# Layer-1 attention of a two-layer model: packed bf16 matmuls with DRAM scratch against VectorE products with positions on the free axis

## The chip, the cores and the metric

The kernel runs on one core of one Trainium2 chip. The metric is the device time of one execution in microseconds (us). One core has TensorE (PE in the rows; PEld is its weight load), VectorE (DVE), ScalarE (ACT), GpSimd (POOL) and SyncE (SP, which issues most of the DMAs). Each engine runs its own instruction stream in order; semaphores tie the streams together.

## What is computed

Two layers over x of shape (16, 512, 128), float32. Each layer normalises x over its features and adds an attention part and a feed-forward part. Layer 0 is causal attention of 16 heads over the 512 positions, and a gated recurrence over the 16 batches. Layer 1 is the attention that is changed here, and a mixture of 8 experts. The attention of layer 1 runs over the first axis: each of the 512 positions is a problem of its own, with T = 16 tokens, 16 heads of 8 features and tables of relative positions for keys and for values:

```python
q, k, v = ...                      # (512 * 16 heads, 16 tokens, 8 features)
rel_k = rel_k_table[clip(dist, -16, 16) + 16]
scores = einsum('nqd,nkd->nqk', q, k) + einsum('nqd,qkd->nqk', q, rel_k)
probs = softmax(scores)
attn = einsum('nqk,nkd->nqd', probs, v) + einsum('nqk,qkd->nqd', probs, rel_v)
out = einsum('tbe,fe->tbf', attn, out_w) + out_b
```

## The kernel before

The program is a sequence of blocks with a barrier of all engines between them. X (128 positions x 16 batches x 4 tiles x 128 features) stays in SBUF throughout; BIG is a work area of 96 KB per partition that each block carves anew.

1. Projections and recurrence of layer 0 (lines 235 to 446), one step per batch.
2. Attention of layer 0 (503 to 684): PE makes scores (L571 to L580), DVE takes row maxima (L658), PE makes transposed scores (L598, L604), ACT exponentiates (L635), PE multiplies by the values in four column strips of 32 (L615).
3. Output of layer 0, second normalisation, router logits (709 to 826), one step per batch of 4 tiles. DVE adds the output product to X (L815), adds the tanh part (L817) and normalises (helper `layer_norm`, L93 to L101); GpSimd adds a bias to X (L721), raises the variance to a power (L209) and copies the normalised tile (L730); PE makes the output product (L747), transposes (L758) and makes the logits (L763).
4. Routing and projections of layer 1 (874 to 1102). DVE sorts the tokens by expert (L967 to L1001, ending with `pos_ready`); GpSimd then scatters the 64 tiles of normalised tokens to DRAM (L1099). Beside that a loop of four steps makes Q and K (L1070), V (L1074) and the products of Q with the key table (L1083) on PE, and ACT and DVE split each of them into three bf16 parts (L945, L919, L1012 and so on), which SP writes to the DRAM scratch tensors `q1_parts`, `k1_parts` and `r1_parts`.
5. Attention of layer 1 (1166 to 1455): 32 groups (4 tiles of 32 positions x 8 pairs of heads), each loaded from the scratch. A block of 128 x 128 holds 8 positions x 16 tokens of one head; a mask leaves the 16 x 16 squares that belong to one position. Per group PE makes 16 such score blocks (L1256), DVE their maxima (L1389), SP places the maxima as extra rows of the operand, PE makes 16 transposed blocks (L1273), ACT exponentiates (L1340) and rounds to f16 (L1345), GpSimd takes the rest (L1234), PE multiplies both parts by the values (L1288), DVE evicts (L1398), PE sums the parts and adds the relative values (L1301), DVE normalises (L1444). The order is written out by hand: `skewed1` walks 32 units per loop step, and the stages of a unit stand 2, 16, 20, 22, 31 and 37 units later. A tail of 16 steps transposes (L1312), multiplies by `out_w` (L1319) and adds to X (L1453).
6. The experts (1491 to 1625): 72 blocks of 128 sorted tokens, then a gather by GpSimd (L1623) and the stores.

Blocks 4 and 5 work in 128-row tiles of positions and tokens, mostly in bf16 or f16 parts that together carry float32.

Of the kernel before, what the change touches and what calls it, by code (L numbers as in the profile page):

```python
# [7 lines left out]
F32 = mybir.dt.float32  # L8
# [7 lines left out]
P = 128  # L16
B = 16
# [87 lines left out]
def program(nc, a, out):  # L105
    with ExitStack() as ctx:
# [15 lines left out]
        q1_parts = nc.dram_tensor("q1_parts", [NST, 3, D, NBT * P], BF16, kind="Internal").ap()  # L122
        k1_parts = nc.dram_tensor("k1_parts", [NST, 3, D, NBT * P], BF16, kind="Internal").ap()
        r1_parts = nc.dram_tensor("r1_parts", [NST, 3, 2, P, NBT * P], BF16, kind="Internal").ap()
# [15 lines left out]
        attn_space = ExitStack()  # L140
        OT_all = sb(attn_space, "OT_all", [P, B, S])
        WC = sb(attn_space, "WC", [P, D])
# [547 lines left out]
        XB1 = BIG[:, 0, :].rearrange("p (k t s) -> p k t s", t=B, s=BS)  # L690
# [3 lines left out]
        carved[0] = B * S  # L694
        HS, XS, XT = carve([P, 2, 4, D]), carve([P, 2, 4, D]), carve([P, 2, S])
# [3 lines left out]
        r_ps, log_sb, xs_copied, c_dve, c_pool = (sem(n) for n in ("r_ps", "log_sb", "xs_copied", "c_dve", "c_pool"))  # L699
        xb1_ready = sem("xb1_ready")  # L700
# [3 lines left out]
        psCU = ps(pc, "psCU", [P, NST, D])  # L704

# [3 lines left out]
        with nc.Block() as block:  # L709
            @block.sync  # L710
            def _(sp):
                sp.dma_start(rw[:, :], a["router"]).then_inc(c_in, 16)
                sp.dma_start(ab_row[:, :], a["attn_bo"].to_broadcast([P, D])).then_inc(c_in, 16)

            @block.gpsimd
            def _(pool):
                pool.sem_inc(xs_copied, 2)
                pool.wait_ge(c_in, 32)

                def add_bias(n):  # L720
                    nc.gpsimd.tensor_tensor(b_tiles(X, n), b_tiles(X, n),  # L721
                                            ab_row[:, :].unsqueeze(1).to_broadcast([P, NST, D]), ALU.add).then_inc(c_pool, 1)
                add_bias(0)

                def body(b, s, last):
                    if not last:
# [4 lines left out]
                two_steps(pool, body)  # L731

            @block.tensor
            def _(pe):
                pe.wait_ge(c_in, 32)
# [3 lines left out]
                pe.sem_inc(xT_ps, 2)  # L739
                pe.sem_inc(y_ps, 2)  # L740
                pe.sem_inc(r_ps, 2)

                def output(n, s):

                    pe.wait_ge(x1_ready, n + 1)
# [356 lines left out]
        pr.close()  # L1102

# [597 lines left out]
```

## Time and profile before

| | us |
|---|---|
| runs of the kernel before | 2184.66, 2189.89, 2216.91 |
| median | 2189.89 |
| span of the profiled execution (first to last instruction) | 2251.3 |
| TensorE matmul busy, share of the span | 1538.2, 68% |
| VectorE | 1340.0, 60% |
| ScalarE | 969.4, 43% |
| GpSimd | 638.9, 28% |

The profiled execution has only its span as its own time, and that is longer than the runs without a profile. Busy time is the union of an engine's instructions; matmuls overlap, so that a mean duration times a count exceeds the busy time. PEclk is the granted TensorE clock as a share of 2.4 GHz: 1.00 is the upper of its two levels, 0.50 the lower one of 1.2 GHz, and a figure between them is a mean over a stretch.

### The profile page before, as it was taken

The numbers are of one execution on the slowest core, as the hardware profiler recorded it, in microseconds if no ns is written. First come the engines' busy times: TensorE is split into PE (matmuls) and PEld (weight loads), VectorE is DVE, ScalarE is ACT, GpSimd is POOL, SyncE is SP. The second block draws the span as 40 slices with busy tenths as digits, with TensorE's granted clock in tenths as the row PEclk, the third lists the DMA queues.
The fourth block names the chain that finished last, engine by engine and source line by source line (L and its number), as shares of the span: only waits on it lengthen the run. The fifth ranks groups of instructions, "written<-read, shape, count | busy, mean of one in ns | idle before, by whom it ended". The sixth has DMA issues, their size and how long they took to land. (4 is left out here: it accounts for less than half of the span.)

```text
span 2251.3 us, 48891 instructions
## 1 busy us (share of the span) xinstructions
PE 1538.2 (68%) x15966; PEld 1072.7 (48%) x15967; DVE 1340.0 (60%) x3035; ACT 969.4 (43%) x2015; POOL 638.9 (28%) x606
## 2 busy tenths in 40 slices
PE   5677646777777677775642472588988898688830
PEld 3333323333333333334532342588888898566620
DVE  5445456777677677765751476587777865344421
ACT  3334324555455455552221472365555655344310
POOL 2334300000000000003427202366656658000046
PEclk8878867898889889896555686698888968899975
DMA  5666742224223422310002355544444540311123
GB/s 173 170 182 166 191 123 71 54 54 99 59 54 65 94 54 54 73 40 7 0 24 86 127 205 136 90 78 77 82 74 82 88 74 8 96 45 47 45 60 103
DMA packets 124113, 191.77 MB, mean 85 GB/s; under 512 B 27728, under 2 KB 104272, under 8 KB 111568
## 3 DMA queue, kind: packets, MB, share of 16 engines
q1 hardware_dynamic: 119312, 176.83, 33.2%
q0 software_dynamic: 4096, 8.40, 1.3%
q10 hardware_dynamic: 576, 4.72, 0.5%
q8 instruction: 94, 1.54, 0.3%
q14 instruction: 35, 0.29, 0.0%
HBM read 99.43 MB, written 84.93 MB: 82 GB/s over the span
## 5 line engine op out<-in xcount | busy, mean ns | idle before, releaser
L658 DVE TENSOR_REDUCE NM<-psS 128x1 f32<-128x512 f32 (+3 forms) x1024 | 429.8, 472 | 185.7 <-PE psS L580 178.3
L635 ACT ACTIVATE BIG<-psST 128x512 f32<-128x512 f32 (+1 forms) x768 | 362.1, 523 | 374.4 <-PE psST L604 372.7
L1234 POOL TENSOR_TENSOR HX<-HX 128x512 f16<-128x512 f32 x256 | 301.7, 1182 | 208.2 <-ACT HX L1345 207.7
L571 PE MATMUL psS<-BIG 48*128 48x512 bf16 (+3 forms) x1024 | 164.7, 334 | 208.8 <-DMA BIG<-v_stack 98.6
L1340 ACT ACTIVATE HX<-psST 128x512 f32<-128x512 f32 x256 | 152.9, 597 | 245.6 <-PE psST L1273 244.3
L1389 DVE TENSOR_REDUCE NM<-psS 128x4 f32<-128x512 f32 x256 | 174.6, 684 | 120.7 <-PE psS L1256 119.9
L553 POOL TENSOR_TENSOR BIG<-BIG 128x128 f32<-128x128 f32 x64 | 26.1, 407 | 711.0 <-DVE BIG L676 711.0
L571 PEld LDWEIGHTS psS<-BIG 48*128 48x128 bf16 x1024 | 51.4, 97 | 340.5 <-DVE NM L658 205.2
L1288 PE MATMUL psO<-HX,VG 128*128 128x128 f16 x2048 | 181.8, 240 | 35.5 <-DVE HX L1398 34.5
L615 PE MATMUL psO<-BIG 128*32 128x512 f32 (+3 forms) x2048 | 191.0, 470 | 0.0
L1288 PEld LDWEIGHTS psO<-HX,VG 128*128 128x128 bf16 x2048 | 145.4, 109 | 42.9 <-DVE HX L1398 40.9
L1301 PE MATMUL psF<-RV,HX 128*128 128x18 f32 x1024 | 162.2, 286 | 1.0 <-DVE BIG L1444 1.0
L598 PE MATMUL psST<-BIG 50*128 50x512 bf16 (+3 forms) x1024 | 155.3, 324 | 10.7 <-DMA BIG<-NP 5.0
L1345 ACT CAST HX<-HX 128x512 f16<-128x512 f32 x256 | 156.2, 611 | 0.0
L1301 PEld LDWEIGHTS psF<-RV,HX 128*128 128x128 f32 x1024 | 155.0, 225 | 1.3 <-issue 1.1
L1256 PE MATMUL psS<-BIG 104*128 104x128 bf16 x1024 | 114.5, 244 | 56.7 <-DMA BIG<-r_parts 51.6
L1623 POOL DMA_INDIRECT HX<-sorted_y,pos x64 | 61.4, 960 | 264.7 <-DMA sorted_y<-BIG 245.5
L1273 PE MATMUL psST<-BIG 107*128 107x128 bf16 x1024 | 113.9, 241 | 16.8 <-DMA BIG<-NP 16.5
L1595 PE MATMUL psGU<-BIG 128*128 x288 | 105.4, 489 | 22.3 <-issue 19.1
L1256 PEld LDWEIGHTS psS<-BIG 104*128 104x128 bf16 x1024 | 88.5, 124 | 65.4 <-DMA BIG<-r_parts 46.4
L1533 DVE SCALAR_TENSOR_TENSOR BIG<-BIG,psGU 128x352 f32<-128x352 f32 x72 | 37.5, 521 | 132.2 <-ACT BIG L1564 132.2
L576 PE MATMUL psS<-BIG 64*128 64x128 bf16 x1024 | 113.7, 236 | 0.0
(176 smaller groups left out, 2983.9 us busy)
## 6 DMA issues: line engine op xcount, KB each, us to landing
v_stack<-OT_all SPq DMA_DIRECT2D x16, 1024.0 KB, 4.8
BIG<-v_stack SPq DMA_DIRECT2D x16, 1024.0 KB, 13.2
BIG<-q_stack SPq DMA_DIRECT2D x32, 384.0 KB, 5.9
BIG<-k_stack SPq DMA_DIRECT2D x32, 384.0 KB, 9.2
r_parts<-r SPq DMA_DIRECT2D x24, 512.0 KB, 3.6
BIG<-q_parts SPq DMA_DIRECT2D x192, 64.0 KB
BIG<-k_parts SPq DMA_DIRECT2D x192, 64.0 KB
BIG<-r_parts SPq DMA_DIRECT2D x32, 384.0 KB
```

The source lines that it names most:

```text
L571: nc.tensor.matmul(psS[:, (2 * u + ab) % 3, c0:c1], QS[r, s, 2 * g + hp, qb * P:(qb + 1) * P], KS[r, s, 2 * g + hp, 0:(qb + 1) * P], start ...
L598: nc.tensor.matmul(psST[:, (2 * v + ab) % 3, c0:c1], KS[r, s, 2 * g + hp, kb * P:(kb + 1) * P], QS[r, s, 2 * g + hp, q0:S], start=True, st ...
L615: ins = nc.tensor.matmul(psO[GW * h:GW * (h + 1), q0:S], VG[:, s, kb, HG * g + h, :], PR[:, (v - 1 + h // 2) % PRING, h % 2, c0:c1], start ...
L635: nc.scalar.activation(PR[:, v % PRING, ab, 0:w], psST[:, (2 * v + ab) % 3, 0:w], ACT.Exp)\
L658: ins = nc.vector.tensor_reduce(NM[:, g % 2, n:n + 1], psS[:, (2 * u + ab) % 3, c0:c0 + (qb + 1) * P], AX.X, ALU.max, negate=True)
L1234: nc.gpsimd.tensor_tensor(P21[:, v % RING, :], PR1[:, v % RING, :], P11[:, v % RING, :], ALU.subtract).then_inc(p21_done, 1)
L1256: ins = nc.tensor.matmul(psS1[:, u % 2, n * P:(n + 1) * P], QS1[0:MROW, g, h, k, :], KS1[0:MROW, g, h, k, :], start=True, stop=True)
L1288: ins = nc.tensor.matmul(psO1[:, v // 2 % 2, n * P:(n + 1) * P], VG1[:, g, k, 64 * h:64 * h + P], part[:, v % RING, n * P:(n + 1) * P], st ...
L1301: ins = nc.tensor.matmul(psF1[:, t, :], OS1[:, v // GU1 % 2, t].rearrange("p k s -> p (k s)"), RV1[:, t, :], start=True, stop=True)
L1340: nc.scalar.activation(PR1[:, v % RING, :], psST1[:, v % 2, :], ACT.Exp).then_inc(exp1_done, 1)
L1345: nc.scalar.copy(P11[:, v % RING, :], PR1[:, v % RING, :]).then_inc(p11_done, 1)
L1389: nc.vector.tensor_reduce(NM1[:, g % 2, h * NBT + 4 * c:h * NBT + 4 * c + 4], psS1[:, u % 2, :].rearrange("p (k s) -> p k s", k=4), AX.X, ...
```

## The change

Layer 0 and the experts stay as they are, with their lines moved up. Block 3 also makes Q, K and V of layer 1, with features on the partitions: `QT1`, `KT1` and `VT1` hold 128 features x 16 tokens x 512 positions each, in float32. Normalisation and tanh work in place in HX, and the copy by GpSimd goes. Blocks 4 and 5 become one block without DRAM scratch. Routing stays; the projections, the three-way splits, the packed score blocks and the tail go. The new attention:

- Scores. A set of products on DVE (L1008) is (K + key table) x Q for four query tokens and the keys at one distance c, rotated modulo 16; a set is cut into two instructions where the rotation wraps, as the table's entry then differs. The first half of the queries works in 64 sets of 4 x 256 positions, the second in 32 sets of 4 x 512. In each half 12 of 32 pairs of parity and distance wrap, so there are 88 and 44 instructions. PE adds the 8 features of each head with four matmuls of 32 columns each (L1101), and ACT copies (L921).
- Softmax over the 16 keys. Each half has two maxima and two sums on DVE (L1017: 256 positions x 16 keys, read with a step of 512 elements) and a reciprocal (L1022). For the first half GpSimd subtracts and multiplies, 16 instructions each (L908, L912); for the second DVE does it, in four each (L1064, L1074). ACT exponentiates 2048 elements at a time (L926).
- Weighted values. In 32 steps k of two sets each, PE spreads the probabilities of four queries over the features with four matmuls of 32 rows x 128 columns, into four PSUM banks (L1115); DVE multiplies by V plus the value table (L1054); GpSimd adds the two sets (L915, 2048 elements); PE multiplies the sum by `out_w` and accumulates over 8 steps (L1124). The spread of a set waits until DVE is done with the set before it, as there is one PSUM area for it. After each 8 steps ACT adds the bias (L950), PE transposes 16 tiles (L1135) and DVE adds to X (L1028).

```diff
@@ block 3
+                    for k in range(3):
+                        if n:
+                            pe.wait_ge(qkv_sb, 3 * n - 2 + k)
+                        nc.tensor.matmul(psP3[:, k, :], WP[:, k, :], flat(XT[:, n % 2]), start=True, stop=True)\
+                          .then_inc(qkv_ps, 1)
...
-                    wait_apart(pool, xs_ready, b + 1)
-                    nc.gpsimd.tensor_copy(b_tiles(HX, b), XS[:, s]).then_inc(xs_copied, 1)
@@ blocks 4 and 5, GpSimd
+                pool.wait_ge(max_ready, 2)
+                for c in range(B):
+                    nc.gpsimd.tensor_tensor(SC[0][:, c], SC[0][:, c], M1[0], ALU.subtract).then_inc(sub_ready, 1)
+                pool.wait_ge(recip_ready, 1)
+                for cc in range(HB):
+                    for c in (cc, cc + HB):
+                        nc.gpsimd.tensor_tensor(SC[0][:, c], SC[0][:, c], M1[0], ALU.mult).then_inc(p_ready, 1)
+                for k in range(NPV):
+                    pool.wait_ge(pv_ready, 2 * k + 2)
+                    nc.gpsimd.tensor_tensor(PV[:, k % 3, 0], PV[:, k % 3, 0], PV[:, k % 3, 1], ALU.add).then_inc(pv_added, 1)
@@ DVE, scores
+                            if u >= 2:
+                                dve.wait_ge(pq_used, u - 1)
...
+                            for i0, i1, k0, delta in runs(half, r, t % B):
+                                q0 = half * HB + r + 2 * i0
+                                ins = nc.vector.scalar_tensor_tensor((PQ0, PQ1)[half][:, r, i0:i1, :],
+                                                                     keys(KT1, k0, i1 - i0)[:, :, s],
+                                                                     relk1[:, delta + MAXREL:delta + MAXREL + 1],
+                                                                     keys(QT1, q0, i1 - i0)[:, :, s], ALU.add, ALU.mult)
+                            ins.then_inc(pq_ready, 1)
...
+                    nc.vector.tensor_reduce(M1[half][:, c], SC[half][:, :, c].rearrange("p c s -> p s c"), AX.X, op)\
+                      .then_inc(signal, 1)
@@ DVE, weighted values
+                        dve.wait_ge(spread_done, 2 * k + g + 1)
...
+                            ins = nc.vector.scalar_tensor_tensor(PV[:, k % 3, g, i0:i1, :], keys(VT1, k0, i1 - i0),
+                                                                 relv1[:, delta + MAXREL:delta + MAXREL + 1],
+                                                                 psA1[:, i0:i1, :], ALU.add, ALU.mult)
+                        ins.then_inc(pv_ready, 1)
@@ PE, weighted values
+                    pe.wait_ge(p_ready, 2 * (k % HB) + g + 1 if half == 0 else B + c // 4 + 1)
+                    if 2 * k + g:
+                        pe.wait_ge(pv_ready, 2 * k + g)
+                    for i in range(4):
+                        rows = slice(32 * i, 32 * i + 32)
+                        ins = nc.tensor.matmul(psA1[:, i, :], spread1[rows, r, :], SC[half][rows, c, :], start=True, stop=True)
+                    ins.then_inc(spread_done, 1)
...
+                for k in range(NPV):
+                    q, cc = k // HB, k % HB
+                    if cc == 4 and q:
+                        pe.wait_ge(x2_done, q)
+                    spread(k, 0)
+                    if k >= 2:
+                        summed(k - 2, 0, 2)
+                    spread(k, 1)
+                    if k >= 2:
+                        summed(k - 2, 2, 4)
+                    if cc == 3 and q:
+                        turned(q - 1, 2 * k + 2)
```

The stream of PE in the attention of layer 1, before: one unit of the loop and the start of the next (`psS` are scores, `psST` transposed scores, `psO` weighted values, `psF` summed parts).

```order
L1256 MATMUL psS<-BIG 128x128 x4
L1271 REGISTER_ALU
L1273 MATMUL psST<-BIG 128x128 x4
L1281 REGISTER_ALU
L1283 REGISTER_ALU
L1288 MATMUL psO<-HX,VG 128x128 x8
L1301 MATMUL psF<-RV,HX 128x18 x2
```

The stream of PE at the weighted values, now: the two spreads of each step k (into `psA`), each followed by half of the output product of step k - 2 (into `psY`; `WC` holds `out_w` there).

```order
L1115 MATMUL psA<-OT_all,spread 128x512 x4
L1124 MATMUL psY<-BIG,WC 128x512 x2
L1115 MATMUL psA<-OT_all,spread 128x512 x4
L1124 MATMUL psY<-BIG,WC 128x512 x2
L1115 MATMUL psA<-OT_all,spread 128x512 x4
L1124 MATMUL psY<-BIG,WC 128x512 x2
```

Six kinds of small matmuls per unit, each kind of another unit of the pipeline, became two kinds of 512 columns, of which the second lies between two spreads.

The stream of DVE, now, from the second half of the scores to the weighted values (`PQ` and `BIG` take products, `C` and `LOG` the maxima, sums and reciprocals, `OT_all` and `HX` hold the scores of the two halves).

```order
L1008 SCALAR_TENSOR_TENSOR BIG<-BIG,relk 128x2048 x9
L1017 TENSOR_REDUCE C<-OT_all 128x256 x2
L1022 RECIPROCAL C<-C 128x512
L1008 SCALAR_TENSOR_TENSOR BIG<-BIG,relk 128x2048 x8
L1054 SCALAR_TENSOR_TENSOR BIG<-BIG,relv,psA 128x2048 x4
L1017 TENSOR_REDUCE LOG<-HX 128x256
L1054 SCALAR_TENSOR_TENSOR BIG<-BIG,relv,psA 128x2048
L1054 SCALAR_TENSOR_TENSOR BIG<-BIG,relv,psA 128x1536
L1054 SCALAR_TENSOR_TENSOR BIG<-BIG,relv,psA 128x512
L1017 TENSOR_REDUCE LOG<-HX 128x256
```

The sums and the reciprocal of the first half stand ahead of the last eight products, and the softmax of the second half is laid between the weighted values of the first.

The stream of GpSimd from routing to the experts, now:

```order
L903 DMA sorted_x<-HX,pos 9216x128 x64
L908 TENSOR_TENSOR OT_all<-OT_all,C 128x512 x16
L912 TENSOR_TENSOR OT_all<-OT_all,C 128x512 x16
L915 TENSOR_TENSOR BIG<-BIG 128x2048 x32
```

The scatter, which stood in a block of its own beside the projections, is now followed in the same stream by work of the attention.

## Rows read from the trace of the kernel before

**Rows 1.** Stretches: length, busy and (x)count of PE, PEld, DVE, ACT, POOL; PEclk, DMA, GB/s
```profile
0.00:287.00 287.00, 189.72 (x578) 99.82 (x579) 137.05 (x287) 96.01 (x174) 101.62 (x88) 0.83 0.67 180
...
1022.00:1147.00 125.00, 80.05 (x328) 69.04 (x328) 82.99 (x257) 31.36 (x64) 51.99 (x48) 0.52 0.01 2
...
1171.00:1373.00 202.00, 100.89 (x448) 71.78 (x448) 93.93 (x194) 95.80 (x174) 63.20 (x64) 0.72 0.39 141
...
1401.00:1908.00 507.00, 432.58 (x5152) 413.11 (x5149) 371.44 (x704) 281.23 (x512) 311.78 (x265) 0.82 0.43 73
```

**Rows 2.** Groups by line: line, engine, forms, count, busy us, mean ns, idle before
```profile
L1389 DVE TENSOR_REDUCE NM<-psS 128x4 f32<-128x512 f32 x256 | 174.6, 684 | 120.7 <-PE psS L1256 119.9
```

**Rows 3.** End of routing (timeline) and of the attention (by source: ns min/median/max, starts)
```profile
1171.10 0.19 DVE L1001 CAST eb<-r 1x72 int32<-1x72 f32 x1
...
L1453 DVE TENSOR_TENSOR X<-psO,X x16: 691/692/693, 1913.1 to 1932.9; 128x512 f32 x16
```

**Rows 4.** DVE instructions of two tensors, by source line: ns min/median/max
```profile
L369 DVE SCALAR_TENSOR_TENSOR BIG<-BIG,C x16: 682/688/1503, 35.5 to 290.9; 128x512 f32<-128x512 f32 x16
L1533 DVE SCALAR_TENSOR_TENSOR BIG<-BIG,psGU x72: 520/521/523, 1954.6 to 2156.1; 128x352 f32<-128x352 f32 x72
```

**Rows 5.** A stepped operand in SBUF, and reciprocals, by line
```profile
L676 DVE RECIPROCAL BIG<-BIG 128x16 f32<-128x16 f32 x64 | 14.8, 232 | 0.1
L1442 DVE RECIPROCAL RI<-psF 128x32 f32<-128x32 f32 x32 | 11.0, 343 | 8.1 <-PE psF L1301 8.1
L992 DVE TENSOR_TENSOR r<-psRT,r 128x512 f32<-128x512 f32 x1 | 1.0, 1011 | 0.0
```

**Rows 6.** Timeline of block 3: start us, length us, engine, line
```profile
1080.98 1.26 POOL L721 TENSOR_TENSOR X<-X,ab_row 128x512 f32 x1
...
1081.18 1.61 DVE L817 TENSOR_TENSOR X<-X,BIG 128x512 f32 x1
...
1087.76 1.72 POOL L721 TENSOR_TENSOR X<-X,ab_row 128x512 f32 x1
...
1088.27 0.68 DVE L815 TENSOR_TENSOR X<-psB,X 128x512 f32 x1
...
1088.98 1.04 DVE L817 TENSOR_TENSOR X<-X,BIG 128x512 f32 x1
```

**Rows 7.** GpSimd and the period of block 3, by source line: ns min/median/max, first and last start
```profile
L721 POOL TENSOR_TENSOR X<-X,ab_row x16: 1257/1262/1718, 1026.6 to 1131.7; 128x512 f32 x14, 128x512 f32<-128x512 f32 x2
L1099 POOL DMA_INDIRECT sorted_x<-HX,pos x64: 954/958/1366, 1171.6 to 1253.0; - x64
L815 DVE TENSOR_TENSOR X<-psB,X x16: 678/684/692, 1030.7 to 1137.7; 128x512 f32 x14, 128x512 f32<-128x512 f32 x2
```

**Rows 8.** Timelines of PE in blocks 1 and 2, two records for each float32 matmul
```profile
35.91 0.97 PEld L434 LDWEIGHTS psH<-BIG 128*128 128x128 f32 x8
...
36.92 2.74 PE L438 MATMUL psG<-BIG 128*128 128x512 f32 x6
...
600.38 0.34 PE L571 MATMUL psS<-BIG 48*128 48x384 bf16 x2 [0.64 <-DVE NM L658]
600.55 0.22 PE L576 MATMUL psS<-BIG 64*128 64x128 bf16 x2
...
601.22 1.06 PE L615 MATMUL psO<-BIG 128*32 128x512 f32 x8
602.29 0.28 PE L571 MATMUL psS<-BIG 48*128 48x256 bf16 x2
```

**Rows 9.** A handover from DVE to PE in block 3, timeline
```profile
1085.85 1.11 DVE L101 TENSOR_SCALAR BIG<-X,mv,rstd 128x128 f32 x4 [1.13 <-POOL rstd L209]
...
1087.02 1.12 PE L758 MATMUL psA<-ident,BIG 128*128 128x128 f32 x4 [1.55 <-DVE BIG L101]
```

**Rows 10.** Evictions and transposes of the tail of block 5, by source and by line
```profile
L1364 ACT COPY OT<-psS x16: 585/585/589, 1910.2 to 1931.0; 128x512 f32<-128x512 f32 x16
...
L1312 PE MATMUL psS<-ident,OST 128*128 128x128 f32 x64 | 10.7, 298 | 1.6 <-ACT OST L1354 1.6
```

More of the change, by code:

```diff
@@ new lines, in _ @@
+                for b in range(B):
+                    if b + 1 < B:
+                        output(b + 1)
+                    pe.wait_ge(xs_ready, b + 1)
+                    if b:
+                        pe.wait_ge(xT_sb, b)
+                    for t in range(4):
+                        ins = nc.tensor.transpose(psA2[:, t, :], HX[:, b, t, :], ident[:, :])
+                    ins.then_inc(xT_ps, 1)
+                    if b:
+                        of_xt(b - 1)
+                of_xt(B - 1)
@@ L795, in _ @@
+                tanh(0)
+                for b in range(B):
+                    if b + 1 < B:
+                        tanh(b + 1)
+                    act.wait_ge(xT_ps, b + 1)
+                    if b >= 2:
+                        act.wait_ge(qkv_ps, 3 * (b - 1))
+                    nc.scalar.copy(flat(XT[:, b % 2]), flat(psA2[:, :, :])).then_inc(xT_sb, 1)
+                    if b:
+                        of_xt(b - 1)
+                of_xt(B - 1)
             @block.vector
@@ L874, in program, with runs, keys @@
+        def runs(half, r, c):
+            t0 = half * HB + r
+            n = min(max((B - c - t0 + 1) // 2, 0), 4)
+            return [x for x in ((0, n, t0 + c, c), (n, 4, t0 + 2 * n + c - B, c - B)) if x[0] < x[1]]
+        def keys(t, k0, n):
+            return t[:, k0:k0 + 2 * n - 1:2, :]
         with nc.Block() as block:
@@ new lines, in _ @@
+                nc.scalar.copy(relv1[:, :], psY1[:, 2, 0:NREL]).then_inc(relv_ready, 1)
+                for t in range(B):
+                    copied(t)
+                act.wait_ge(scattered, 16 * NTILE)
+                for t in range(B):
+                    copied(B + t)
+                    if 4 <= t < 12 and t % 2 == 0:
+                        exps(0, (t - 4) // 2)
+                for n in range(4):
+                    exps(1, n)
+                for q in range(4):
+                    act.wait_ge(y_sum, HB * (q + 1))
+                    if q >= 2:
+                        act.wait_ge(y_turned, q - 1)
+                    nc.scalar.activation(YT[:, q % 2], psY1[:, :, :], ACT.Identity, bias=bout[:, 0:1]).then_inc(y_out, 1)
@@ new lines, in _ @@
+                dve.wait_ge(d_in, 16 * 5)
+                for t in range(B):
+                    products(t)
+                for t in range(B):
+                    products(B + t)
+                    if t == 1:
+                        dve.wait_ge(s_copied, B)
+                        over_keys(0, 0, ALU.max, max_ready)
+                        over_keys(0, 1, ALU.max, max_ready)
+                    if t == 11:
+                        dve.wait_ge(exp_ready, 4)
+                        over_keys(0, 0, ALU.add, sum_ready)
+                        over_keys(0, 1, ALU.add, sum_ready)
+                        inverse(0)
@@ new lines, in summed @@
+                def summed(k, i0, i1):
+                    q, cc = k // HB, k % HB
+                    pe.wait_ge(pv_added, k + 1)
+                    if cc == 0 and q:
+                        pe.wait_ge(y_out, q)
+                    for i in range(i0, i1):
+                        ins = nc.tensor.matmul(psY1[:, i, :], wout[:, :], PV[:, k % 3, 0, i, :],
+                                               start=(cc == 0), stop=(cc == HB - 1))
+                    if i1 == 4:
+                        ins.then_inc(y_sum, 1)
```

784 lines of the change are left out of this document (199 added, 585 removed).

## The prediction

> **What bounds the kernel now.** I read the stretches by block first, then the groups by line, then timelines of the places that resemble the new code. The attention of layer 1 is the longest block that changes: 507 us, in which PE is busy for 432.6 at a granted clock of 0.82, a mix of both levels [rows 1]. VectorE waits for it: 119.9 of the 120.7 us that it idles before its maxima end with a score matmul [rows 2]. The projections take another 202 us in which no engine is busy for much over 100: three engines hand bank after bank to each other [rows 1]. All that the change replaces lies between the end of routing at 1171.3 us and the last addition to X at 1932.9 + 0.7 = 1933.6 us [rows 3]: 762.3 us. Barriers fence that stretch, so a saving there reaches the end undiminished; the experts after it are the same code.
>
> **Price of a DVE instruction.** 512 elements take 688 ns and 352 take 521 [rows 4]: 1.044 ns per element and 0.153 us fixed. So 1024 elements cost 1.222 us and 2048 cost 2.291, and a set cut in two pays 0.153 more. Row L369 has both inputs in SBUF, L1533 one in PSUM; both kinds return here, at one rate.
>
> The Trainium skill (Vector Engine (DVE) Microarchitecture Reference, Points that are easy to get wrong) says the contrary for the first kind: a scalar_tensor_tensor with two SBUF sources that aren't bf16 runs at half rate. By that L369 would take about 1.2 us; it takes 0.688, so the trace disagrees, and the rule stays as a rival.
>
> **Scores.** First half: 64 x 1.222 + 24 cuts x 0.153 = 81.9 us. Second: 32 x 2.291 + 12 x 0.153 = 75.1. PE hides: four matmuls of 32 columns run side by side, since four heads of 512 columns (two records each) begin at 601.22 and the next matmul at 602.29 [rows 8], 1.07 us; a set of 256 columns needs less, also at the lower level, and DVE runs up to two sets ahead. ACT's copy (0.585) [rows 10] hides too.
>
> The softmax stands on DVE's own path. Four reductions read 256 x 16 elements with a step. No row shows a stepped reduction. The bounds are the plain rate, 4.4 us, and the one row with a stepped SBUF operand, L992, 1011 ns [rows 5], thus 1.676 ns per element: 7.0 us. I take 7.0, the row that resembles it: 28.0 us. A reciprocal took 232 ns for 16 elements and 343 for 32 [rows 5]; 512 cost 3.7 us by the slope and 5.5 by proportion; I take 5.5.
>
> GpSimd's subtractions and multiplications cost DVE time. At 1081.18 L817 (two SBUF inputs) began while GpSimd's L721 ran until 1082.24; it ended at 1082.79, about 0.55 us later, in 1.61 us. L721 itself took 1.72 the next time, and L817 again ended 0.54 after it. L815, with an input in PSUM, ran in the midst of that L721 in 0.68 [rows 6]. So two-tensor instructions from SBUF and GpSimd's exclude each other; those that read PSUM don't. The products read SBUF: all 16 subtractions, and the eight multiplications that fit between the last eight products, push DVE back by 1.262 [rows 7] each: 24 x 1.262 = 30.3. The bounds are 0 and 40.4 (all 32). The scatter (64 x 0.958 plus 0.3 of issue, 81 us) [rows 7] lies beside the first half. At its longest, 1.366, it lasts 107 us; the first four key steps of the second half and the maxima cover that. Passing to the weighted values: 2 us. Scores in all: 81.9 + 75.1 + 28.0 + 5.5 + 30.3 + 2 = 222.8.
>
> **Weighted values.** A set is a chain: spread on PE, product on DVE, next spread. No row shows four row strips of 32 at once. Two strips of 64 do run together (two matmuls of 384 columns between 600.38 and 600.55) and four column strips do [rows 8], so I take 1.07; one after another they would take four times 0.91 (three 512-column float32 matmuls in 2.74) [rows 8]. A handover is 0.06 (1086.96 to 1087.02) [rows 9]. With two of them: 1.07 + 2.291 + 0.12 = 3.48. Half an output product, 2 x 0.91 = 1.82, hides behind the product on DVE, and GpSimd's addition (at most 4 x 1.262 = 5.0 per two sets) hides within 7.0; if either came out longer than its cover it would set the pace. At the upper level: 64 x 3.48 + 24 x 0.153 = 226.4. At the lower one PE is the bound, 2.0 + 3.64 + 0.12 = 5.76 per set: 372.3. The old attention was granted 0.82, the recurrence 0.83 [rows 1], that is 36% of the time at the lower level: 263 us. I take half that share, as PE has fewer gaps of waiting for DMAs: 64 / (0.82 / 3.48 + 0.18 / 5.76) + 3.7 = 243.5.
>
> The Trainium skill (TensorE: Matmul & The Clock Gate, Measured speedup vs the span model) has four row strips of 512 columns at 3.07 times the serial rate. Worked out from 3.64 us that is an estimate of 1.19 us for a spread, 8 us more over 64; no row here shows it.
>
> Between the sets DVE does four reductions, eight 2048-element operations and a reciprocal: 28.0 + 18.3 + 5.5 = 51.8. In each of 12 gaps the next spread (1.19 with its handovers) is hidden: 37.5 remain. If GpSimd's addition took SBUF first each time, the eight operations would cost 31 us more; DVE issues first, so I take 0. Three turns (16 transposes x 0.167 [rows 10], 2.29 on DVE, handovers) cost 15.3. The tail is the last addition 5.0, four matmuls 3.64, ACT at most 4 x 0.585 = 2.3, the last turn 5.3: 16.2.
>
> **Sum.** 222.8 + 243.5 + 37.5 + 15.3 + 16.2 = 535 in place of 762: 227 saved. Block 3 gains three projections per batch, 3 x 0.91 = 2.7 us on PE at the upper level. It was paced by DVE at (1137.7 - 1030.7) / 15 = 7.13 us [rows 7], and PE was busy for 80 / 16 = 5.0 at a clock of 0.52 [rows 1]. At the upper level 2.5 + 2.7 hides; at the lower one 10.5 is the bound, 54 us more in all; a shorter wait behind GpSimd could give 13. I take a loss of 10, for three more loads, the last projections and some time at the lower level. Net 217 us: the span becomes 2034. Runs without a profile have 2189.89 / 2251.3 = 0.973 of the span now; kept as a ratio that gives 1979 us.
>
> **Rivals.**
> - PE stays at the lower level. For it: block 3 was at 0.52 [rows 1]; against: blocks with 512-column matmuls were above 0.8. The sets cost 129 more, block 3 44, turns and tail 14: 2221 of span, 2161 us, within 2%. Chance 0.05.
> - GpSimd's additions exclude the weighted products too, since V comes from SBUF. Against it L815. Per step 5.0 + 2.29 + 1.19 + 2.29 = 10.8 in place of 7.6: 102 more, 2136, 2078 us. Chance 0.07.
> - Products from SBUF run at half rate: 64 x 1.07 + 32 x 2.13 = 137 more, 2171, 2111 us. Row L369 speaks against it. Chance 0.04.
> - The four row strips of a spread do not overlap. Then a spread is 3.84, PE holds the chain, and at the old attention's clock (6.25 and 11.3 per set) the sets cost 237 more: 2209 us, within 2%. If their weight loads queue too (eight in 0.97 us [rows 8]), 7.2 and 13.2 per set cost 311 more: 2345 of span, 2281 us, slower. It decides from a mean spread of 1.07 + 217 / 64 = 4.5 us on. Against it the pairs in the rows; for it that four strips from four row groups into four banks stand in no row. Chance 0.08: 0.03 same, 0.05 slower.
> - The change brings less since a new stage binds: GpSimd's additions alone are 32 x 5.0 = 160 of some 300 us, so that is left out.
>
> **How the numbers follow.** The forecast has 0.76. Its own bounds: reductions at the plain rate 21 less, the clock always at the upper level 17 less, block 3 23 less; block 3 at the lower level 44 more, the old clock share 20 more, additions first 31 more. That is about 1920 to 2070 us. The range goes on to 2120 to take in the next two rivals; beyond it lie the lower level and the serial strips, 0.13. A measurement of this kernel can tell about 2% from no change (the runs before span 1.5%). Faster by more: 0.76 + 0.07 + 0.04 = 0.87; within 2%: 0.05 + 0.03 = 0.08; slower: 0.05.
>
> **What would show it.** L1054's median near 2.3 us beside GpSimd's L915, and the starts of its sets about 3.5 us apart; L1115's four matmuls within 1.1 us; L1017 near 7.0 us each; L1008 near 1.22 and 2.29, longer by 1.26 only where L908 or L912 stand beside it; some 220 us from the end of routing to the first L1054, some 300 from there to the last L1028; block 3 at 7 to 8 us per batch. The prediction is wrong if the sets stand 5 us or more apart, if L1008 takes twice its price, or if block 3 grows by over 40 us.

## The result, and the profile of the changed kernel

The changed kernel took 2019.05 us (median of four runs, 2017.85 to 2023.65) beside 2188.05 (2184.66 to 2216.91) for the kernel before on the same chip: a ratio of 0.9204 over the runs (0.923 between the two medians), with a 95% interval of 0.9146 to 0.9262. It is faster, by 169 us between the medians. The profiled execution of it spans 2016.0 us and took 2017.85 itself, so 2 us outside the span are all that separates the two. The forecast was 1979, with a range of 1920 to 2120. The direction and the range were right; the number was 40 us, 2%, too low.

Stretches of after, with the columns of [rows 1]: block 3 as there, then the first half of the scores, the second half with the softmax, the weighted values, and the tail.

```profile
1022.00:1147.00 125.00, 88.84 (x424) 60.91 (x424) 86.40 (x257) 53.28 (x96) 36.10 (x32) 0.89 0.01 3
1171.80:1253.00 81.20, 59.25 (x504) 12.12 (x504) 80.71 (x88) 8.79 (x15) 63.86 (x57) 0.65 0.14 46
1253.00:1391.00 138.00, 57.23 (x276) 7.39 (x272) 116.11 (x50) 16.76 (x21) 105.06 (x35) 0.60 0.01 4
1391.00:1683.00 292.00, 212.61 (x799) 73.07 (x796) 208.36 (x104) 13.56 (x7) 162.80 (x38) 0.90 0.00 0
1683.00:1698.40 15.40, 9.32 (x31) 4.87 (x29) 2.29 (x1) 1.97 (x1) 4.22 (x1) 0.85 0.00 0
```

The two long stretches of before, 202 us and 507 us, have become one in which VectorE is busy 80.7 of 81.2 us, one in which it has holes, and one in which it alternates with PE. The DMA share fell from 0.39 and 0.43 to 0.14 beside the scatter, and then to 0.01 and less.

The replaced stretch ends and begins here (VectorE by source line, the first two answering to [rows 3], the others to [rows 5, 7]; ns minimum/median/maximum, first and last start):

```profile
L992 DVE CAST eb<-OT_all x1: 185/185/185, 1171.6 to 1171.6; 1x72 int32<-1x72 f32 x1
L1028 DVE TENSOR_TENSOR X<-psA,X x4: 2291/2292/2292, 1519.0 to 1696.1; 128x2048 f32<-128x2048 f32 x4
...
L1017 DVE TENSOR_REDUCE C<-OT_all x4: 7020/7038/7112, 1262.7 to 1351.0; 128x256 f32<-128x4096 f32 x4
L1017 DVE TENSOR_REDUCE LOG<-HX x4: 7130/7152/7182, 1407.7 to 1490.9; 128x256 f32<-128x4096 f32 x4
...
L1022 DVE RECIPROCAL C<-C x1: 3353/3353/3353, 1358.0 to 1358.0; 128x512 f32<-128x512 f32 x1
...
L814 DVE TENSOR_TENSOR X<-psB,X x16: 682/684/692, 1030.6 to 1134.2; 128x512 f32<-128x512 f32 x16
```

From 1171.8 to 1696.1 + 2.3 = 1698.4 are 526.6 us, where the forecast had 535 in place of 762.3. Block 3 runs at (1134.2 - 1030.6) / 15 = 6.91 us per batch, 7.13 before.

The groups of the weighted values (busy us, mean ns, idle before and its releaser):

```profile
L915 POOL TENSOR_TENSOR BIG<-BIG 128x2048 f32<-128x2048 f32 x32 | 160.6, 5018 | 129.2 <-DVE BIG L1054 129.2
L1054 DVE SCALAR_TENSOR_TENSOR BIG<-BIG,relv,psA 128x2048 f32<-128x2048 f32 (+3 forms) x88 | 153.1, 1762 | 83.5 <-PE psA L1115 83.4
```

VectorE's only wait there is for the spread, 83.4 of 83.5 us; GpSimd waits for VectorE, and no wait of VectorE there ends with GpSimd. One set and the next, on PE and on VectorE (timelines: start us, length us):

```profile
1571.41 1.14 PE L1115 MATMUL psA<-HX,spread 32*128 32x512 f32 x8 [0.35 <-DVE BIG L1054]
1572.48 1.98 PE L1124 MATMUL psY<-BIG,WC 128*128 128x512 f32 x4
1575.11 1.14 PE L1115 MATMUL psA<-HX,spread 32*128 32x512 f32 x8 [0.64 <-DVE BIG L1054]
```
```profile
1568.80 2.47 DVE L1054 SCALAR_TENSOR_TENSOR BIG<-BIG,relv,psA 128x1536 f32<-128x1536 f32 x2 [1.35 <-PE psA L1115]
1572.61 2.35 DVE L1054 SCALAR_TENSOR_TENSOR BIG<-BIG,relv,psA 128x2048 f32<-128x2048 f32 x1 [1.34 <-PE psA L1115]
```

The spread begins 0.14 after the product ends (1568.80 + 2.47 to 1571.41) and the next matmul follows 1.07 later: the four row strips overlap. A set is 2.35 us of product and 1.34 of waiting, and the next spread begins 1575.11 - 1571.41 = 3.70 us after this one. The output matmuls (1572.48 + 1.98 = 1574.46) end before VectorE's product does (1572.61 + 2.35 = 1574.96).

The second half of the scores holds what the forecast did not have in this form (VectorE's timeline; GpSimd's subtractions by source line; ScalarE and PE at the end of VectorE's first wait):

```profile
1276.63 37.71 DVE L1008 SCALAR_TENSOR_TENSOR BIG<-BIG,relk 128x1536 f32<-128x1536 f32 x27
...
1323.60 12.43 DVE L1008 SCALAR_TENSOR_TENSOR BIG<-BIG,relk 128x2048 f32<-128x2048 f32 x4 [9.25 <-PE psA L1101]
1344.03 13.98 DVE L1017 TENSOR_REDUCE C<-OT_all 128x256 f32<-128x4096 f32 x2 [8.00 <-ACT OT_all L926]
...
1361.32 25.19 DVE L1008 SCALAR_TENSOR_TENSOR BIG<-BIG,relk 128x2048 f32<-128x2048 f32 x8
1391.46 2.35 DVE L1054 SCALAR_TENSOR_TENSOR BIG<-BIG,relv,psA 128x2048 f32<-128x2048 f32 x1 [4.95 <-PE psA L1115]
```
```profile
L908 POOL TENSOR_TENSOR OT_all<-OT_all,C x16: 1252/1266/38651, 1276.8 to 1340.8; 128x512 f32<-128x512 f32 x16
```
```profile
1319.16 1.91 ACT L926 ACTIVATE OT_all<-OT_all 128x2048 f32<-128x2048 f32 x1 [25.44 <-POOL OT_all L908]
1320.97 1.05 ACT L921 COPY HX<-psA 128x512 f32<-128x512 f32 x2
1321.59 3.64 PE L1101 MATMUL psA<-BIG,uo_h 128*32 128x512 f32 x16 [9.90 <-ACT HX L921]
```

GpSimd's first subtraction began at 1276.81, 0.2 us after VectorE's products, and lasted 38.65 us: 27 product instructions ran back to back from 1276.63 to 1314.3, and it ended 1.1 us after the last of them. ScalarE's exponentials waited for GpSimd (25.44), ScalarE's copies stood behind the exponentials in its queue, PE waited for the copies (9.90) and VectorE for PE (9.25). Then products and subtractions alternated one by one (four products in 12.43 instead of 9.2), VectorE waited for the last exponentials (8.0), and the last eight products alternated with the multiplications (25.19 instead of 18.3). Together 9.25 + 8.0 + 3.3 + 6.9 = 27.4 us.

### The profile page after: what moved, and what is told of

It is laid out like the page before. It is cut to its first block and busy times, and to the rows that moved or that the text cites. A ratio compares the mean times of both kernels' runs of the same rounds, so it can differ in the third digit from the quotient of the medians.

```text
span 2016.0 us, 34573 instructions
## 1 busy us (share of the span) xinstructions
PE 1324.7 (66%) x11871; PEld 653.6 (32%) x11872; DVE 1262.3 (63%) x2356; ACT 639.2 (32%) x1378; POOL 560.0 (28%) x377
## 3 DMA queue, kind: packets, MB, share of 16 engines
q0 software_dynamic: 4096, 8.40, 1.4%
## 5 line engine op out<-in xcount | busy, mean ns | idle before, releaser
L1054 DVE SCALAR_TENSOR_TENSOR BIG<-BIG,relv,psA 128x2048 f32<-128x2048 f32 (+3 forms) x88 | 153.1, 1762 | 83.5 <-PE psA L1115 83.4
L915 POOL TENSOR_TENSOR BIG<-BIG 128x2048 f32<-128x2048 f32 x32 | 160.6, 5018 | 129.2 <-DVE BIG L1054 129.2
L1124 PE MATMUL psY<-BIG,WC 128*128 128x512 f32 x256 | 137.0, 663 | 3.4 <-ACT BIG L950 1.7
L1233 DVE SCALAR_TENSOR_TENSOR BIG<-BIG,psGU 128x352 f32<-128x352 f32 x72 | 37.5, 521 | 134.4 <-ACT BIG L1264 134.4
L600 PEld LDWEIGHTS psST<-BIG 64*128 64x128 bf16 x2048 | 97.0, 101 | 33.0 <-issue 12.6
L600 PE MATMUL psST<-BIG 64*128 64x64 bf16 x2048 | 107.4, 197 | 0.0
L1101 PE MATMUL psA<-BIG,uo_h 128*32 128x512 f32 x256 | 54.0, 934 | 79.9 <-DVE BIG L1008 70.0
L576 PE MATMUL psS<-BIG 64*128 64x64 bf16 x1024 | 100.1, 201 | 0.0
L1008 DVE SCALAR_TENSOR_TENSOR BIG<-BIG,relk 128x2048 f32<-128x2048 f32 (+3 forms) x44 | 84.6, 2004 | 9.4 <-PE psA L1101 9.3
L903 POOL DMA_INDIRECT sorted_x<-HX,pos x64 | 74.2, 1159 | 43.0 <-DVE eb L992 23.8
L1101 PE MATMUL psA<-PQ,uo_h 128*32 128x256 f32 x512 | 60.6, 560 | 33.2 <-DVE PQ L1008 30.1
L1008 DVE SCALAR_TENSOR_TENSOR PQ<-BIG,relk 128x1024 f32<-128x1024 f32 (+3 forms) x88 | 81.1, 989 | 0.5
```

The source lines that it names most:

```text
L600: ins = nc.tensor.matmul(psST[:, (2 * v + ab) % 3, c0 + 64 * half:c0 + 64 * half + 64], EM[r, 2 + half, :], EM[r, 0, 0:64], start=False, s ...
L915: nc.gpsimd.tensor_tensor(PV[:, k % 3, 0], PV[:, k % 3, 0], PV[:, k % 3, 1], ALU.add).then_inc(pv_added, 1)
L1008: ins = nc.vector.scalar_tensor_tensor((PQ0, PQ1)[half][:, r, i0:i1, :], keys(KT1, k0, i1 - i0)[:, :, s], relk1[:, delta + MAXREL:delta + ...
L1054: ins = nc.vector.scalar_tensor_tensor(PV[:, k % 3, g, i0:i1, :], keys(VT1, k0, i1 - i0), relv1[:, delta + MAXREL:delta + MAXREL + 1], psA ...
L1124: ins = nc.tensor.matmul(psY1[:, i, :], wout[:, :], PV[:, k % 3, 0, i, :], start=(cc == 0), stop=(cc == HB - 1))
```

## Experiments

Ten runs were made, each with the kernel before beside it: twice the kernel before itself, and eight variants of after. Medians of the kernel before were 2202, 2204 and 2209 us in the three groups of runs. In the profiles of after and its variants the end of routing lies between 1168.2 and 1178.9 us, although the code up to there is the same but for the last variant; that scatter is in every span and time. So small differences are read from the replaced stretch, from the end of routing to the last addition to X: 526.6 us in after.

**The kernel before, profiled again (twice).** The forecast scaled the span by 0.973, the ratio of the runs to the first profile's 2251.3. No edit.

> The kernel before, unchanged, profiled once more. The first profile of it has a span of 2251.3 us, while its runs without a profile take 2184.66 to 2216.91; the profile of after has 2016.0 us beside 2018 to 2024. Theory A (being profiled slows the stretches of before that stream scratch through DRAM): the span is again 2240 to 2260, and the 762 us between the end of routing and the last addition to X come again within 10 us. Theory B (that one execution had some long waits for a DMA): the span is 2185 to 2215, the stretch is 695 to 725 us, and ACT's waits for the scratch before the transposes, 66.2 us in the first profile with one of 50.1, are gone or much shorter.

> The kernel before once more. Theory A (the 63 us of the first profile were long waits for the stored projections in that one execution): the span is 2180 to 2215 again. Theory B (such waits come in some share of its executions): another span or time above 2230 shows.

The spans were 2194.3 and 2198.2 us, the times of these executions 2196.13 and 2200.03. The runs of before beside the second went from 2180.44 to 2237.02. The timeline of the first profile of before, in the projections, and then ScalarE's casts and the whole stretch (by source line, and as a window) in the repetition:

```profile
1203.83 0.89 DVE L1038 TENSOR_TENSOR BIG<-psC,r 128x128 f32 x4 [7.92 <-remote]
...
1221.32 0.88 DVE L1038 TENSOR_TENSOR BIG<-psC,r 128x128 f32 x4 [16.61 <-remote]
...
1243.70 0.58 ACT L950 CAST r<-psC 128x512 bf16<-128x512 f32 x1 [50.10 <-remote]
...
1244.31 0.69 DVE L1029 TENSOR_TENSOR BIG<-psC,r 128x512 f32<-128x512 f32 x1 [22.11 <-issue]
...
1260.47 0.58 ACT L950 CAST r<-psC 128x512 bf16<-128x512 f32 x1 [15.67 <-remote]
```
```profile
L950 ACT CAST r<-psC x32: 585/610/640, 1204.6 to 1312.8; 128x512 bf16<-128x512 f32 x32
its engine sat idle before it (us, times) until:
  PE psC L1083: 15.4, 4
```
```profile
1180.30:1878.80 698.50, 555.18 (x5792) 506.25 (x5792) 489.07 (x922) 393.97 (x718) 398.32 (x341) 0.81 0.44 98
```

The first profile had caught an execution in which, from 1195 to 1261 us, VectorE, ScalarE and PE stood still one after another, each until something that the trace names only as remote or issue, that is no instruction of another engine. In the repetition ScalarE's cast waits for PE alone, and the stretch from the end of routing to the last addition takes 698.5 us in place of 762.3: 63.8 less. The second repetition has 716.2 there. The difference between the two lies in the old attention; from the end of routing to its first score both took 168 to 169 us, where the first profile took 229, so some 61 us were the stalls in the projections. Theory B of the first expectation holds in its numbers, though its words "for a DMA" are not shown: what held the engines up stays open. Whether runs of before without a profile, which reach 2237, hold such stalls is not known, as none above 2230 was profiled.

**The first half's softmax on VectorE.**

```diff
-                for c in range(B):
-                    nc.gpsimd.tensor_tensor(SC[0][:, c], SC[0][:, c], M1[0], ALU.subtract).then_inc(sub_ready, 1)
...
+                    nc.vector.tensor_tensor(SC[0][:, c, :], SC[0][:, c, :],
+                                            M1[0].unsqueeze(1).to_broadcast([P, 4, S]), op).then_inc(signal, 1)
```

> The first half's 16 subtractions and 16 multiplications leave GpSimd and become eight VectorE instructions of 2048 elements, four subtractions behind the maxima, two multiplications behind t = 13 and two behind the last products. Theory A (an instruction of GpSimd and a product from SBUF exclude each other, which costs 9.25 + 8.0 us of blocked chain and 3.3 + 6.9 us of longer products, 27.4 us in all): 8 x 2.29 = 18.3 us are added, 4.6 of them in the 4.95 us that VectorE idles before the first weighted product, so the time falls by about 13.7 us to 2005, products of 2048 elements take 2.29 to 2.35 throughout, and VectorE has no idle time over 3 us between the maxima and the last score product. Theory B (the idle times come from the chain of PE and ACT, not from GpSimd): they stay, and the time rises by 10 to 18 us to 2029 to 2037.

Measured 2005.11 us (2002.59 to 2011.11), ratio 0.9145 (0.9092 to 0.9198), span 2004.6. VectorE's timeline, with products as L1001, reductions L1010, subtractions and multiplications L1026, weighted products L1058:

```profile
1266.87 14.07 DVE L1010 TENSOR_REDUCE C<-OT_all 128x256 f32<-128x4096 f32 x2
1280.98 8.90 DVE L1026 TENSOR_TENSOR OT_all<-OT_all,C 128x2048 f32<-128x2048 f32 x4
1289.79 46.75 DVE L1001 SCALAR_TENSOR_TENSOR BIG<-BIG,relk 128x1536 f32<-128x1536 f32 x31
...
1367.17 9.13 DVE L1001 SCALAR_TENSOR_TENSOR BIG<-BIG,relk 128x2048 f32<-128x2048 f32 x4
1376.22 4.48 DVE L1026 TENSOR_TENSOR OT_all<-OT_all,C 128x2048 f32<-128x2048 f32 x2
1380.63 2.34 DVE L1058 SCALAR_TENSOR_TENSOR BIG<-BIG,relv,psA 128x2048 f32<-128x2048 f32 x1
```

No hole is left between the scores and the weighted values, and the last multiplications fill the 4.95 us of the bridge. The replaced stretch took 512.4 us, 14.3 less than in after, and the medians (of different groups) differ by 13.9; theory A had 13.7. So the 27.4 us were GpSimd's, and theory B falls.

**What lets GpSimd in.** Two kernels change where it asks. In the first the maxima stand behind t = 7, so that only uncut sets follow; in the second a cut set's second piece gets a wait of its own.

```diff
-                    if t == 1:
+                    if t == 7:
                         dve.wait_ge(s_copied, B)
...
-                    if t == 11:
+                    if t == 13:
```

> The first half's maxima stand behind t = 7 in place of t = 1 of the second half, the exponentials behind the copies of t = 9 to 12, the sums behind t = 13. From t = 8 on every set of products is one instruction with a wait of its own; between t = 2 and 7 most sets are two, the second without a wait. Theory A (sets cut in two keep GpSimd out, single ones let it in): no subtraction of GpSimd lasts over 4 us, the products behind the maxima stand 3.2 to 3.4 us apart, and the time is 5 to 15 us below 2019. Theory B (any row of products that need not wait keeps GpSimd out): the first subtraction lasts 20 us or more, until PE blocks VectorE, and the time is 2015 to 2035.

```diff
+                                if i0 and half:
+                                    dve.wait_ge(pq_used, u - 1)
```

> As after, but the second piece of each product set of the second half that is cut in two waits for the semaphore that its first piece has waited for, a wait that is already fulfilled. Theory A (GpSimd is kept out because the second pieces follow without a wait): its first subtraction now takes under 6 us in place of 38.65, the 27 products that stood back to back alternate with it, VectorE's idle times of 9.25 and 8.0 us shrink by half or more, and the time is 2008 to 2019. Theory B (the waits have nothing to do with it): the first subtraction again takes over 25 us and the time is 2016 to 2024.

Medians of 2017.09 (2015.68 to 2025.54) and 2017.85 us (2015.58 to 2019.36): neither can be told from after. The subtractions by source line, of the one and of the other, and VectorE's timeline of the first:

```profile
L908 POOL TENSOR_TENSOR OT_all<-OT_all,C x16: 1252/3314/5566, 1312.9 to 1356.1; 128x512 f32<-128x512 f32 x16
```
```profile
L908 POOL TENSOR_TENSOR OT_all<-OT_all,C x16: 1254/1272/34141, 1276.5 to 1340.1; 128x512 f32<-128x512 f32 x16
```
```profile
1312.71 37.42 DVE L1008 SCALAR_TENSOR_TENSOR BIG<-BIG,relk 128x2048 f32<-128x2048 f32 x12
1359.36 13.99 DVE L1017 TENSOR_REDUCE C<-OT_all 128x256 f32<-128x4096 f32 x2 [9.23 <-ACT OT_all L926]
...
1376.65 12.08 DVE L1008 SCALAR_TENSOR_TENSOR BIG<-BIG,relk 128x2048 f32<-128x2048 f32 x4
```

With uncut sets none lasts over 5.6 us, where theory A had 4. VectorE paid in another way: twelve products took 37.42 us instead of 27.5, four took 12.08 instead of 9.2, and it waited 9.23 us for the exponentials, 22 us in all for the 27.4 of after. The replaced stretch is indeed 7.1 us shorter (519.5), within theory A's 5 to 15; the time hides it, since this execution came to the end of routing 7 us later than after's. The added wait, already fulfilled, changed little: 34.1 us, and a stretch of 527.1. So the missing wait is not what kept GpSimd out. That cut sets do is not shown: in both kernels with cut sets behind the maxima all 22 of their pieces kept it out, and uncut products let it in after one, two or three of them in these runs; but in after itself the five uncut ones at the burst's end did not. What decides between the two stays open.

**Without the additions in twos.** PE sums both sets by accumulating.

```diff
-                    nc.gpsimd.tensor_tensor(PV[:, k % 3, 0], PV[:, k % 3, 0], PV[:, k % 3, 1], ALU.add).then_inc(pv_added, 1)
...
+                    for i in range(4):
+                        ins = nc.tensor.matmul(psY1[:, i, :], wout[:, :], PV[:, k % 3, g, i, :],
+                                               start=(cc == 0 and g == 0), stop=(cc == HB - 1 and g == 1))
```

> The additions in twos on GpSimd are left out; PE sums both sets of a step with four output matmuls each in place of two, the result being the same sum. Theory A (the addition is hidden behind PE and VectorE, and halves the output matmuls, so that they hide too): without it a set takes a spread of 1.1 and four matmuls of 0.98, about 5.0 us in place of 3.7, which adds 1.3 x 64 = 83 us, less 4.5 us at the end: about 2097; weighted products still take 2.35. Theory B (GpSimd's 4.5 us additions hold up the weighted products or the spreads): the sets gain back part of it, products fall below 2.30, and the time stays below 2060.

Measured 2079.12 us (2072.78 to 2080.95), 60 above after; the replaced stretch is 57.2 longer (583.8). Groups by line:

```profile
L1121 PE MATMUL psY<-BIG,WC 128*128 128x512 f32 x512 | 244.8, 624 | 3.2 <-ACT BIG L947 3.2
L1051 DVE SCALAR_TENSOR_TENSOR BIG<-BIG,relv,psA 128x2048 f32<-128x2048 f32 (+3 forms) x88 | 153.1, 1762 | 130.8 <-PE psA L1112 130.7
```

And two sets of VectorE's timeline:

```profile
1571.59 2.35 DVE L1051 SCALAR_TENSOR_TENSOR BIG<-BIG,relv,psA 128x2048 f32<-128x2048 f32 x1 [2.35 <-PE psA L1112]
1576.29 2.35 DVE L1051 SCALAR_TENSOR_TENSOR BIG<-BIG,relv,psA 128x2048 f32<-128x2048 f32 x1 [2.35 <-PE psA L1112]
```

The products take 153.1 us in either kernel, to the tenth, so the additions beside them cost these products nothing: the rival of the additions is dead. PE becomes the bound; its sets stand 4.70 us apart at the upper level, not 5.0, which with the tail is (4.70 - 3.70) x 64 - 4.5 = 59.5 us. Theory A holds with a set overrated by 0.3.

**The spreads in turn.** Each of the four matmuls waits for the one before.

```diff
+                        if i < 3:
+                            ins.then_inc(one_spread, 1)
+                            pe.wait_ge(one_spread, 3 * (2 * k + g) + i + 1)
```

> The four matmuls of a spread each wait for the one before, so that their row strips do not overlap; the results are the same. By the theory that the gain rests on the overlap (1.07 us for four strips that take 0.87 to 0.91 each), a spread now takes 4 x 0.91 and three handovers of 0.1 to 0.2, about 4.1 us in place of 1.1, a set 6.7 in place of 3.7, and the 64 sets add about 190 us: about 2210, no faster than before. By the rival (VectorE and the output matmuls set the pace, a spread is mostly hidden), a set stays below 5 us and the time below 2100.

Measured 2397.84 us (2395.62 to 2404.0), ratio 1.0929 (1.0857 to 1.1002): slower than before, whose longest run in this group took 2237.02. PE's timeline, and the window of the weighted values:

```profile
1585.49 3.78 PE L1127 MATMUL psY<-BIG,WC 128*128 128x512 f32 x4
1589.20 5.72 PE L1115 MATMUL psA<-OT_all,spread 32*128 32x512 f32 x8
```
```profile
1391.00:2060.00 669.00, 640.56 (x795) 178.87 (x794) 206.51 (x103) 13.54 (x7) 161.66 (x37) 0.61 0.00 0
```

Without the overlap of the row strips the whole gain is gone, and more. The expected 2210 was too low because it was worked out at the upper level: with one strip at a time PE is busy 640 of 669 us, yet it was granted 0.61, mostly the lower level, and of the 63 distances between sets 35 were 9.2 to 9.4 us and 19 were 12.1, where 6.7 was expected. So the time measured here holds the lower clock and the handovers between the strips beside the lost overlap.

**Reductions in a tree.** Five elementwise instructions on whole rows take the place of each pair of stepped reductions, on top of the softmax on VectorE; first in both halves, then in the first alone.

```diff
-                    nc.vector.tensor_reduce(M1[half][:, c], SC[half][:, :, c].rearrange("p c s -> p s c"), AX.X, op)\
...
+                        link(nc.vector.tensor_tensor(part, four[0], four[1], op))
+                        link(nc.vector.tensor_tensor(part, part, four[2], op))
+                        link(nc.vector.tensor_tensor(part, part, four[3], op))
+                        link(nc.vector.tensor_tensor(part[:, 0:2], part[:, 0:2], part[:, 2:4], op))
+                        nc.vector.tensor_tensor(M1[half], part[:, 0], part[:, 1], op).then_inc(signal, 2)
```

> As e2, and each pair of stepped reductions over 16 keys becomes five VectorE instructions on whole rows of 512 (2048, 2048, 2048, 1024 and 512 elements, two of them in the place of the first reduction, three in that of the second). Theory A (a reduction that steps through SBUF costs 1.68 ns per element, an elementwise instruction 1.044 and 0.153 fixed, also beside GpSimd's additions): a pair takes 7680 x 1.044 + 5 x 0.153 = 8.8 us in place of 14.1, four pairs save 21 us less some 0.1 per link: 1985 against 2005 of e2. Theory B (in the second half these two-input instructions now wait for GpSimd's additions of 4.5 us, which a reduction does not): the two pairs of the second half give back 5 to 18 us, and the time is 1990 to 2003.

> As e6, with the five-instruction reductions in the first half alone, where GpSimd does nothing; the second half keeps the stepped reductions, which in e6 took 14.3 us a pair before and 17 after, since two of the five instructions each waited 4.2 us for one of GpSimd's additions. Theory A (that wait is all that e6 lost): the span is 2 x 2.9 us below e6's 1994.9, about 1989, and the time 1991. Theory B (the second half's waits were hidden elsewhere): no difference from e6, a span of 1993 to 1997.

The first took 1999.69 us (1993.44 to 2008.35), ratio 0.9114 (0.9066 to 0.9161), span 1994.9; the second 1995.13 (1987.33 to 1996.45), ratio 0.9032 (0.8994 to 0.9070), span 1985.5. The second of the five instructions in the first kernel, in either half, and GpSimd's timeline beside the second half:

```profile
L1013 DVE TENSOR_TENSOR PQ<-PQ,OT_all x2: 2292/2292/2292, 1264.5 to 1329.0; 128x2048 f32<-128x2048 f32 x2
L1013 DVE TENSOR_TENSOR PQ<-PQ,HX x2: 6470/6470/6470, 1384.3 to 1456.1; 128x2048 f32<-128x2048 f32 x2
```
```profile
1382.11 6.48 POOL L908 TENSOR_TENSOR BIG<-BIG 128x2048 f32<-128x2048 f32 x1 [4.76 <-DVE BIG L1064]
```

Alone it takes its price; beside GpSimd's addition it starts at 1384.3 behind a link, finds the addition ahead of it, and ends 4.2 us late. A stepped reduction, with one input, did not wait. Theory B of the first expectation holds. For the second the time does not decide: the profiled execution, with a span of 1985.5, was the shortest of its six, and the median lies where theory B had it. The trace does: from the first weighted product to the last addition to X the second kernel took 304.9 us and the first 312.9, so the waits in the second half were not hidden, and theory A holds. The tree saves 5 us a pair where GpSimd is idle and loses 3 where it is not. The replaced stretch took 526.6 us in after, 512.4 with the softmax on VectorE, 507.8 with trees in both halves, and 500.2 with trees in the first half alone.

**One projection in block 3.**

```diff
-                    for k in range(3):
...
+                    nc.tensor.matmul(psP3[:, 0, :], WP[:, 0, :], flat(XT[:, n % 2]), start=True, stop=True)\
+                      .then_inc(qkv_ps, 3)
...
+                        nc.scalar.activation(dst[:, n, :], psP3[:, 0, :], ACT.Identity, **args).then_inc(qkv_sb, 1)
```

> As after, but block 3 makes one of the three feature projections per batch (the query's) and ScalarE copies it into all three places, so that the attention computes with other features; everything has the same shape and place. Theory A (the three projections themselves keep PE busy enough for the upper clock level, which is why they cost nothing): with one of them, the granted clock from 1060 to 1147 us is 0.50 to 0.75 in place of 1.00, and the maxima of the batches still stand 6.9 to 7.2 us apart. Theory B (the clock of block 3 rose for another reason): it stays at 0.95 to 1.00 there. By either the time is within 5 us of 2019, as VectorE sets the pace of block 3.

The time was 2019.82 us. The window from 1060 us on, of this kernel and of after:

```profile
1060.00:1147.00 87.00, 77.31 (x277) 60.55 (x276) 62.39 (x190) 39.73 (x77) 24.61 (x22) 0.52 0.00 1
```
```profile
1060.00:1147.00 87.00, 65.97 (x330) 43.24 (x329) 62.35 (x190) 43.97 (x79) 24.59 (x22) 1.00 0.00 1
```

Theory A: with two projections fewer the granted clock is 0.52 (0.50 in this window before the change), and PE is busy for longer with less work. VectorE's 62.4 us are the same, and its additions to X stand (1134.4 - 1032.3) / 15 = 6.81 us apart, a little under the 6.9 to 7.2 expected.

## Why the forecast was right, and where it was wrong

- **The step that failed is the last one: "kept as a ratio that gives 1979 us".** The span was forecast at 2034 and came out at 2016, 0.9% below. But the excess of 2251.3 over the runs was not spread over the kernel: some 61 us of it were one execution's stalls, inside the stretch that the change removes, and the timeline of the first profile shows them. The rest of the kernel has no such excess: in every later profile the span and the time of that execution differ by 2 us. Taking the 63 us from the removed stretch alone gives 2034 + 2 = 2036, 0.8% above the result. The saving in time was 169 us, not 211. That the number still came within 2% is owed to the stalls being only 3% of the span.
- **Price of a DVE instruction: right.** The first half's products took 81.6 us (1171.8 to 1253.4) for 81.9. The rival of half rate fell: the rows of L1008 and L369 agree. The Trainium skill (Vector Engine (DVE) Microarchitecture Reference, Points that are easy to get wrong) has half rate for two SBUF sources that aren't bf16; the trace disagrees for both lines.
- **Reductions: right, reciprocal not.** 7.04 and 7.15 us for 7.0: the stepped row was the better end of the bounds. The reciprocal took 3.35 where 5.5 was taken and 3.7 was the lower end.
- **Exclusion: 30.3 forecast, 27.4 measured, by another course.** The forecast had each GpSimd instruction push VectorE back by its own length. That was so for four subtractions and eight multiplications, 10 us; the other 17 us came the reverse way, GpSimd locked out for 38.65 us and the chain blocked behind it. That the two sums agree is luck. For the eight softmax operations beside GpSimd's additions nothing was taken, with 31 us as the other bound, and that was right: they took 2.28 to 2.29 us each.
- **A set: 3.70 for 3.48.** The strips overlap in 1.07, as taken; a handover was taken at 0.06 from two engines of another stretch, and VectorE to PE and back cost 1.34 - 1.07 = 0.27 for both, 0.15 over the two handovers taken; the product, 2.35 for 2.291, gives the rest. The Trainium skill (TensorE: Matmul & The Clock Gate, Measured speedup vs the span model) gave an estimate of 1.19 for the spread; the trace has 1.07. Over 64 sets the error is 14 us, and still the weighted values took 291.2 (1391.46 to 1682.64) for 243.5 + 37.5 + 15.3 = 296.3: errors that cancelled. The clock was 0.90, the forecast's mixture 0.91, but the lower level cost some 7 us for the 17 taken, as the sets at its start stood 4.64 us apart (1391.46 to 1396.10) and not 5.76; the softmax between the sets cost some 32 for 37.5, the reciprocal being 2 of the difference, and the turns some 13 for 15.3 (estimates from the distances of the sets beyond 3.70, or 3.82 for a cut one). The rival of serial strips, 2209 to 2281 us, was priced at the old attention's clock of 0.82; made to run in turn, the strips brought 0.61 and 2398 us.
- **Block 3: a loss of 10 forecast, none measured** (6.91 us per batch for 7.13). The clock, 0.52 before, was 0.89 with the three projections; "some time at the lower level" was only the first 38 us, and the one-projection kernel shows the projections themselves as the cause.
- **Tail: 15.8** (1682.64 to 1698.4) for 16.2. The span's error of 18 us is thus 10 in block 3, 3 in the scores (219.7 for 222.8) and 5 in the weighted values.

## What to carry to other kernels

Compare the profiled execution's span with the runs before any sum, and if it is longer, find the wait that holds the difference: what is removed with that stretch must not be scaled over the rest. Work moved to GpSimd cost VectorE nothing here beside products that read PSUM (153.1 us with and without it), and next to nothing beside reductions (7.15 us for 7.04); beside products from SBUF it either pushed them back or waited itself, 38.65 us in one place, and whoever waits for it waits too. Reading one tensor from SBUF is no safeguard: in block 3 of after the normalisation (L101) takes 1.28 us in place of 0.34 where GpSimd's L720 runs beside it. Row strips that run together can carry a whole change: in turn, they made this one 9% slower than before.

## What the runs showed of the hardware that was not expected

- One GpSimd instruction with two SBUF inputs waited 38.65 us behind 27 back-to-back VectorE instructions that also read two SBUF tensors; elsewhere in after the two alternated, one of each. The Trainium skill (SBUF — State Buffer, Who interferes with whom) says that a VectorE instruction with two SBUF inputs contends with a GpSimd one that reads SBUF, and that issue order decides who blocks. By that the subtraction, begun at 1276.81, would have gone ahead of the second product, begun at 1278.36; the trace agrees for the pairs that alternate and not for the burst.
- Leaving matmuls out lowered PE's granted clock from 1.00 to 0.52, from the upper level of 2.4 GHz to nearly always the lower of 1.2, and PE's busy time rose from 65.97 to 77.31 us for less work.
- A stepped reduction in SBUF costs (7.04 - 0.15) / 4096 = 1.68 ns per element, the tree of whole rows 9.0 us for what took 14.07.
